# A four-layer graph network on one core: the routed sums moved into the blocks' stage, the last routing's logits behind the first layer, expert weights fetched ahead

### What is the reference?

```
x = x + L0_gnn(ln(x), edges)      # mean over neighbours, two 256x256 layers
x = x + L0_ffn(ln(x))             # 2 of 8 experts for all tokens
x = x + L1_gnn(ln(x), edges)      # GCN, layer norm, relu
x = x + L1_ffn(ln(x))             # each token: 2 of 6 experts, three 256x256 layers
x = x + L2_gnn(ln(x), edges)      # aggregate, then gelu(agg @ W1 + b1) @ W2 + b2, hidden 1024
x = x + L2_ffn(ln(x))             # each token: 2 of 8 experts, hidden 512
x = x + L3_gnn(ln(x), edges)      # graph attention, 4 heads
x = x + L3_ffn(ln(x))             # all 8 experts for all tokens, weights from a softmax
```

```
top_w, top_i = jax.lax.top_k(softmax(relu(x @ rw1 + rb1) @ rw2 + rb2), 2)
routing_weights = softmax(top_w)
combined = jnp.sum(sel * routing_weights[..., None], axis=2)   # sel: rows of the two experts picked
...
w = softmax(mean(x, axis=0) @ Wr + br)                          # L3_ffn; the batch is 1, so w is per token
h = relu(bn(x @ W1[e] + b1)); h = relu(bn(h @ W2[e] + b2)); y = h @ Wo[e] + bo
out = sum over e of y * w[:, e]
```

### What does the change do?

It has four parts. (1) `routed_sum` goes; SP's reads and DVE's sums stand at the end of their streams in the same block as the experts (`routed_blocks`). SP itself waits for the scatters. The reads come as 10 half-blocks of 2 tiles through five buffers that lie in `m.xT`, free there; SP waits for `summed[b - 5]` before it reuses one. DVE waits for its own results after each pick of each half-block, 20 times in all. (2) In g2 SP loads both experts' weights of e2 behind the adjacency tiles, and e2's `load_pair` only raises the semaphore. (3) n10 writes its normed rows to `m.o`, and SP loads e4's first expert's weights into `m.xn` from the start of n10. (4) In e4 PE's first layer of the first block stands ahead of the logits and of the batch norm's transposes, and DVE makes the low parts of all of x ahead of batch norm and softmax.

```diff
@@ phase_norm, sync @@
+            if ahead is not None:
+                for tile, src in ahead:
+                    sp.dma_start(tile, src).then_inc(ahead_in, 16)
+                sp.wait_ge(ahead_in, 16 * len(ahead))
@@ phase_gather, sync, behind the loads of the adjacency tiles @@
+            if ahead is not None:
+                sp.wait_ge(y_low, NB)
+                for tile, src in ahead():
+                    sp.dma_start(tile, src).then_inc(ahead_in, 16)
+                sp.wait_ge(ahead_in, 16 * len(ahead()))
@@ routed_blocks @@
+        HB, SB = NT // 2, 5
...
+        pairs = m.xT[:, :, :].rearrange("p k n -> p (k n)").rearrange("p (b u q d) -> p b u q d", b=SB, u=2, q=2)
@@ routed_blocks, sync @@
                 stages(weights, nothing, nothing, nothing)
+                for u in range(YB):
+                    sp.wait_ge(y_put[u], 16 * RT * len(range(u, NBK, YB)))
+                for b in range(HB):
+                    whole = min(2, N // P - b * 2)
+                    if b >= SB:
+                        sp.wait_ge(summed[b - SB], 1)
+                    for u in range(2):
+                        row = u * NP + b * 2 * P
+                        sp.dma_start(pairs[:, b % SB, u, 0:whole, :],
+                                     r.pair_y[row:row + whole * P, :].rearrange("(t p) d -> p t d", p=P)).then_inc(got[b], 16)
...
@@ routed_blocks, vector (the loop of routed_sum is removed) @@
                 stages(weights, turn, layer, last)
-            for b in range(NB):
-                dve.wait_ge(got[b], 64 if b == NB - 1 else 32)
-                for u in range(2):
-                    for t in range(b * TB, (b + 1) * TB):
...
-                    if u == 0:
+                own = Steps(dve, own_sem)
+                for b in range(HB):
+                    dve.wait_ge(got[b], 64 if b == HB - 1 else 32)
+                    for u in range(2):
+                        for q in range(2):
+                            t = b * 2 + q
+                            R = first if t == NT - 1 else P
+                            own.step(dve.scalar_tensor_tensor(m.x[0:R, t, :], pairs[0:R, b % SB, u, q, :], pair_w[0:R, u, t:t + 1],
+                                                              m.x[0:R, t, :], ALU.mult, ALU.add))
                         dve.wait_ge(own_sem, own.n)
+                    dve.sem_inc(summed[b], 1)
@@ phase_experts, load_pair @@
-                for i in range(NL):
-                    eng.dma_start(w_sb[i][:, u, :, :], mats[i](e)).then_inc(w_in[u], 16)
+                if isinstance(e2, int) and not picked and u < loaded:
+                    eng.sem_inc(w_in[u], 16 * NL)
+                else:
+                    for i in range(NL):
+                        eng.dma_start(w_sb[i][:, u, :, :], mats[i](e)).then_inc(w_in[u], 16)
@@ phase_experts, tensor @@
-            if dense:
-                pe.wait_ge(r_loaded, 32)
...
-                mm.then_inc(logits_made, 1)
-            if bn is not None:
-                pe.wait_ge(bn_in, 16 * 5 * NH)
...
-                pe.wait_ge(bn_dve, 1)
...
             layer0(0, 0)
             if dense:
+                pe.wait_ge(r_loaded, 32)
...
+                mm.then_inc(logits_made, 1)
+                pe.wait_ge(bn_in, 16 * 5 * NH)
...
+                pe.wait_ge(bn_dve, 1)
                 pe.wait_ge(w_ready, 1)
@@ phase_experts, vector @@
                 x_rest(0)
                 low_weights(dve, 0, 0, 0, first_low)
+            for b in range(0 if picked else 1, NB):
+                x_rest(b)
             if bn is not None:
...
                 dve.tensor_copy(m.wd[:, :, :], L).then_inc(w_ready, 1)
-            for b in range(0 if picked else 1, NB):
-                x_rest(b)
@@ program @@
-            lambda: phase_gather(nc, m, "g2", m.xn, "keep"),
+            lambda: phase_gather(nc, m, "g2", m.xn, "keep",
+                                 ahead=lambda: [(v[:, u, :, :], w(u)) for v, w in zip(weight_views(m, [FH]), mats2) for u in range(2)]),
...
-            lambda: phase_norm(nc, m, "n10", m.x, m.xn, m.xT),
+            lambda: phase_norm(nc, m, "n10", m.x, m.o, m.xT, ahead=[(v[:, 0, :, :], w(0)) for v, w in zip(weight_views(m, [256, 256]), mats3)]),
```

More of the change, by code:

```diff
@@ L652, in phase_counts, with phase_norm @@
         prepare(nc, m, mats, all_stored)
-def phase_norm(nc, m, name, src, out, outT=None, gamma=None, beta=None, scale=None, finish=None, kept=None, twice=False):
+def phase_norm(nc, m, name, src, out, outT=None, gamma=None, beta=None, scale=None, finish=None, kept=None, twice=False,
+               ahead=None):
     sem = nc.alloc_semaphore
@@ L767, in _, with phase_gather @@
                         mm.then_inc(turned, 1)
-def phase_gather(nc, m, name, y, kind, w=None, w_self=None, bias=None, gamma=None, beta=None, kept=None):
+def phase_gather(nc, m, name, y, kind, w=None, w_self=None, bias=None, gamma=None, beta=None, kept=None, ahead=None):
     sem = nc.alloc_semaphore
@@ L1390, in routed_blocks @@
         h_parts = [[sb(f"h{i}_{s}", [P, 2, FT[i], RB], F32R) for s in ("high", "low")] for i in range(NH)]
+        HB, SB = NT // 2, 5
+        got = [sem(f"{name}_got{b}") for b in range(HB)]
+        summed = [sem(f"{name}_summed{b}") for b in range(HB)]
+        own_sem = sem(f"{name}_sum")
+        first = N - (NT - 1) * P
+        pairs = m.xT[:, :, :].rearrange("p k n -> p (k n)").rearrange("p (b u q d) -> p b u q d", b=SB, u=2, q=2)
         x_rows, y_rows = sb("x_rows", [P, XB, RT, D]), sb("y_rows", [P, YB, RT, D])
@@ L1405, in _ @@
                 stages(weights, nothing, nothing, nothing)
+                for u in range(YB):
[8 more added lines that the diff above has]
+                                     r.pair_y[row:row + whole * P, :].rearrange("(t p) d -> p t d", p=P)).then_inc(got[b], 16)
+                        if whole < 2:
+                            row += whole * P
+                            sp.dma_start(pairs[0:first, b % SB, u, whole, :], r.pair_y[row:row + first, :]).then_inc(got[b], 16)
             @block.gpsimd
@@ L1544, in _ @@
                 stages(weights, turn, layer, last)
[L1547 to L1554, removed]
-            for b in range(NB):
-                whole = min(TB, N // P - b * TB)
-                for u in range(2):
-                    row = u * NP + b * BLK
-                    sp.dma_start(pairs[:, u, b * TB:b * TB + whole, :],
-                                 pair_y[row:row + whole * P, :].rearrange("(t p) d -> p t d", p=P)).then_inc(got[b], 16)
-                    if whole < TB:
-                        row += whole * P
-                        sp.dma_start(pairs[0:first, u, NT - 1, :], pair_y[row:row + first, :]).then_inc(got[b], 16)
-        @block.vector
-        def _(dve):
-            own = Steps(dve, own_sem)
-            for b in range(NB):
-                dve.wait_ge(got[b], 64 if b == NB - 1 else 32)
-                for u in range(2):
-                    for t in range(b * TB, (b + 1) * TB):
-                        R = first if t == NT - 1 else P
-                        ins = dve.scalar_tensor_tensor(m.x[0:R, t, :], pairs[0:R, u, t, :], pair_w[0:R, u, t:t + 1],
-                                                       m.x[0:R, t, :], ALU.mult, ALU.add)
-                        own.step(ins)
-                    if u == 0:
```

33 lines of the change are left out of this document (17 added, 16 removed).

### What does the profiler show before the change?

How to read it: one execution, slowest core, us unless ns; L and a number is a source line. 1 busy time by engine, 2 the same in 40 slices (tenths; PEclk the granted TensorE clock), 3 DMA queues, 4 the chain that set the end, 5 groups by cost and what they waited for, 6 DMA issues and landing times. The chain is left out here.

```text
span 2480.2 us, 38997 instructions
## 1 busy us (share of the span) xinstructions
PE 1941.6 (78%) x12631; PEld 1564.9 (63%) x12632; DVE 1519.1 (61%) x2808; ACT 1130.5 (46%) x2105; POOL 367.5 (15%) x319
## 2 busy tenths in 40 slices
PE   4888888949649659829795499644999995999997
PEld 2455554539625348704594499624988884788886
DVE  7997772454555356650335555377999995555554
ACT  0468882125221148610443277423443442566674
POOL 1000000000100037700000477422000000001010
PEclk9999999969869869959897599866999996899999
DMA  1235554210033136543101355321333220000001
GB/s 52 95 139 210 209 208 153 78 35 1 5 124 113 36 109 194 154 167 128 35 1 49 124 168 170 109 75 52 96 103 101 75 73 28 2 26 13 26 13 42
DMA packets 135056, 222.59 MB, mean 90 GB/s; under 512 B 18237, under 2 KB 100669, under 8 KB 134771
## 3 DMA queue, kind: packets, MB, share of 16 engines
q1 hardware_dynamic: 124775, 192.62, 23.0%
q0 software_dynamic: 10128, 27.93, 3.6%
HBM read 146.26 MB, written 74.24 MB: 89 GB/s over the span
## 5 line engine op out<-in xcount | busy, mean ns | idle before, releaser
L877 PE MATMUL g_ps<-g_at,g_y 128*128 128x512 f16 x1170 | 261.7, 384 | 125.5 <-DMA g_at<-counts_t_high 119.9
L2024 DVE TENSOR_TENSOR e_h_low<-x_feat,e_h_high 128x512 fp32r<-128x512 f32 (+1 forms) x240 | 169.5, 709 | 233.7 <-ACT e_h_high L1862 233.7
L877 PEld LDWEIGHTS g_ps<-g_at,g_y 128*128 128x128 f16 x1170 | 115.3, 99 | 266.6 <-DMA g_at<-counts_t_high 121.1
L2318 DVE SCALAR_TENSOR_TENSOR att_masked<-dinv_row,att_thr,x_feat 128x512 fp32r<-128x512 f32 x400 | 276.8, 747 | 9.2 <-PEq L2150 3.0
L1861 ACT ACTIVATE x_feat<-e_hps,e_b 128x512 f32<-128x512 f32 (+1 forms) x240 | 177.7, 741 | 209.8 <-issue 99.6
L2426 PE MATMUL att_ps<-att_xl_parts,att_masked 128*128 128x260 f32 x1600 | 244.3, 291 | 22.3 <-DVE att_masked L2318 20.9
L2426 PEld LDWEIGHTS att_ps<-att_xl_parts,att_masked 128*128 128x128 f32 x1600 | 211.0, 189 | 40.6 <-DVE att_masked L2318 32.4
L478 DVE TENSOR_TENSOR hot_key<-o_tok,dinv_row x240 | 195.7, 816 | 0.0
L526 PE MATMUL count_ps<-hot_key,hot_lo 128*128 x960 | 178.6, 311 | 18.4 <-DVE hot_key L478 14.5
L1771 PE MATMUL e_yps<-e_w_high,e_h_high 128*128 128x256 f32 (+1 forms) x640 | 183.0, 286 | 2.2 <-DVE e_h_low L2024 2.2
L1771 PE MATMUL e_yps<-e_w_high,e_h_low 128*128 128x256 f32 (+1 forms) x640 | 181.7, 284 | 0.0
(11 more groups left out here) (481 smaller groups left out, 4725.5 us busy)
## 6 DMA issues: line engine op xcount, KB each, us to landing
g_at<-counts_t_high SPq DMA_DIRECT2D x12, 2560.0 KB
x_feat<-counts_high SPq DMA_DIRECT2D x40, 640.0 KB, 4.1
e_w_in<-in_L_ffn_W SPq DMA_DIRECT2D x35, 512.0 KB, 3.8
e_w_in<-in_L_ffn_expert_w SPq DMA_DIRECT2D x56, 256.0 KB, 3.8
counts_t_high<-turn_high SPq DMA_DIRECT2D x20, 640.0 KB, 4.6
counts_t_low<-turn_low SPq DMA_DIRECT2D x20, 640.0 KB, 5.9
counts_high<-count_row SPq DMA_DIRECT2D x20, 640.0 KB, 2.9
counts_low<-count_row SPq DMA_DIRECT2D x20, 640.0 KB, 4.1
```

Of the source, the lines that this page charges most:

```text
L877: pe.matmul(ps[:, k, :], y2[:, part, s, k * P:(k + 1) * P], at[:, b % 2, :, s, :], start=(s == 0 and part == 0), stop=False, skip_group_ch ...
L2024: dve.tensor_tensor(h_parts[i][1][:, v % 2, f, 0:w], h_sb[i][:, f, 0:w], h_parts[i][0][:, v % 2, f, 0:w].bitcast(F32), ALU.subtract).then_ ...
L2318: dve.scalar_tensor_tensor(S[:, n % RING, :], EL[:, it % 2, u - 1, :], thr[:, t, h:h + 1], A[:, t, :], ALU.is_gt, ALU.mult).then_inc(maske ...
```

### What were the times without the change?

| | |
|---|---|
| median of 3 runs | 2481.78 us (2480.57 to 2483.63) |
| the profiled execution | 2481.93 us, of which its span is 2480.2 us |
| PE busy | 1941.6 us, 78% |
| PE weight loads | 1564.9 us, 63% (beside PE) |
| DVE busy | 1519.1 us, 61% |
| ACT busy | 1130.5 us, 46% |
| POOL busy | 367.5 us, 15% |
| TensorE clock, mean | 0.89 of full speed |
| DMA | 222.59 MB, mean 90 GB/s |

### What did the forecast say?

PE, busy for 78% of the span, bounds the kernel; only seams where PE waits can move. Terms -7.9 - 8.7 - 4.7 + 7.2 = -14.1 take 2481.93 to 2467.8, against the median 2467.7; 8 in 10: 2459.5 to 2476.

### Did it help?

Run time went down by 0.55%.

The changed kernel runs in 2469.08 us (median of 5, 2467.17 to 2471.57); the one before in 2481.78 (5 runs by then, 2480.57 to 2485.43). The ratio is 0.9945, 95% interval 0.9931 to 0.9960: faster by 12.7 us where 14.1 were forecast. The profiled execution took 2469.37 us with a span of 2467.6, 12.6 less than before, at a mean clock of 0.89 as before.

The account below looks back on a forecast made before the run.

Parts of the forecast that it names:

- The first landing: Start of the routed sums in e1 and e3: the first half-block takes 4.1 us to arrive, bounds 4.0 and 5.6.
- the stall of DVE between the sums: Routed sums in e1 and e3: DVE waits for no reads between the sums, counted as nothing.
- the ring of five: Routed sums' five buffers: they don't hold DVE up if reads land in 4 us; buffers are free 7.4 us early.
- The waits: Routed sums: 20 DVE waits on its own results, 0.12 us each, with ten signals at 0.02; sums take 18.6 us.
- The worst bound for part 1: Routed sums of e1 and e3 together: at worst the change there gives -8.4 us.
- The way to the routing weights: e4, first layer ahead of the logits: the logits end at 2110.7, 2.8 us later than 2107.89.
- The bias products and transposes: e4, behind the softmax up to the loop: all 40 bias products at low clock, 22.5 us against 18.1, +4.4.
- the step that I trust least: The clock in e4: 33 logits fast in 3.7 us, 47 low in 10.1, then all bias products low.
- a first layer without a rise: Rival in e4: first layer ends before the clock rises, 5.1 us, logits 17.2; 3.9 later, total 2471.6; chance 0.15.
- the high clock through all the logits: Rival in e4: logits take 8.8 us in place of 13.8, e4 loses 2.2, total 2462.7; chance 0.17.

Follow-up runs that it names:

- e4: Not a run: the kernel's phase with logits, batch norm and softmax before its loop; its seam took 65.4 us in the kernel before, 73.0 in the changed kernel.
- sep_block: The changed kernel with the same routed sums moved to a block of their own behind the experts' block: 2489.98 us, ratio 1.0022 to the kernel before.
- part1_alone: The kernel before with only the first part of the change, the routed sums inside the experts' block: 2469.89 us, ratio 0.9944 to the kernel before.
- two_ahead: The changed kernel with at most two half-blocks of reads under way at once: 2476.2 us, ratio 0.9973 to the kernel before.
- sum_chain: The changed kernel with each add waiting for the add before last, half-block signal on its last add: 2465.21 us, ratio 0.9919 to the kernel before.
- no_e2: The changed kernel with e2's weights loaded in e2 again instead of ahead in g2: 2473.61 us, ratio 0.9957 to the kernel before.
- no_n10: undo_pe with n10 writing to its old tile and e4 loading its first weights itself: 2465.29 us, ratio 0.9921 to the kernel before.
- undo_order: The changed kernel with the old order of both PE and DVE in e4: 2465.1 us, ratio 0.9918 to the kernel before.
- undo_pe: The changed kernel with only PE's old order in e4, DVE's low parts still early: 2463.09 us, ratio 0.9909 to the kernel before.
- warm: The changed kernel with 24 unused dense products added in e4 before PE's wait for the routing weights: 2466.89 us, ratio 0.9938 to the kernel before.
- e3: Not a run: the kernel's second routed phase; from POOL's wait to the last sum 31.4 us in the kernel before, 23.4 in the changed kernel.

### Why was the prediction right, step by step?

**Part 1, predicted -7.9 and -8.7, measured -6.1 and -8.0.** The mechanism (the DRAIN goes beside the sums, at unchanged length) is shown by sep_block, the size by part1_alone. The first landing was 3.4 us where I took 4.1, a gain. The term that was mis-sized is the stall of DVE between the sums, which I put at nothing ("no wait of DVE between them"): I priced the ring of five and the first half-block, and forgot that ten reads go out at once. The wait for the second half-block cost 1.9 and 0.9 us in this profile; that it comes from sharing the DMA engines with three later half-blocks is likely and not shown (two_ahead). The waits were dearer too: a half-block took 1.93 us where I took 1.86, since a wait with its signal is nearer to 0.17 than to 0.12 us (sum_chain). The worst bound for part 1 was added up wrongly; with 5.6 and 20.8 us it is -9.2 and not -8.4, which changes no chance.

**Part 2, predicted -4.7, measured -4.4,** shown by no_e2.

**Part 3, predicted 0,** and 0 in the timeline of no_n10, with the logits first.

**Part 4, predicted +7.2, measured +7.6 in the profile and 6.7 (undo_order) by the ratios.** The sum was right, its terms were not. The way to the routing weights was predicted +2.8 and took +5.3: the first layer started 3.1 us later in its phase than the logits had, not 1.65 (POOL's low parts took 3.56 us, not 2.51, since DVE's low parts of x, moved ahead, ran beside them; undo_order, where they don't, has 2.58, and undo_pe, where they do, 3.57; the rest is that ACT began e4 18.93 us after n10's first row in place of 18.38, which profiles without part 3 show too), and the high clock lasted 2.3 us into the logits, not 3.7. The bias products and transposes were predicted +4.4, all low, and took +2.4, since the clock rose for 3.4 us among them. In three of the six profiles of this order they were all low, 22.9 us to the loop where the prediction had 22.5; in the other three the clock was high for a part, as here. So the first error is in about equal parts the late start and the clock's moment in the logits, and the second is the clock's moment alone, which I had named as the step that I trust least. That they cancel, +2.5 against -2.0, is luck. Over the six profiles e4 cost 6.9 to 11.1 us against the kernel before. Of the rivals, a first layer without a rise occurred in two of the six (no_e2 and sum_chain), but there the logits began on the high clock and took 14.0 us, not 17.2; the high clock through all the logits occurred in none, 11.97 us being the shortest.

The total, too, is nearer than its terms: part 1 brought 2.5 us less than forecast and e2's clock, which is in no term, 1.3 more.

What I did not ask is whether a part should be kept by itself: the forecast had part 4 as a loss, and it is one.

### What carries over to other kernels?

Before an `nc.Block()` ends, look which queue drains longest and put the next work of the other engines inside the block: here 8 to 9 us of POOL's DRAIN were hidden twice, and the two phases ended 6.1 and 8.0 us sooner; with the same sums behind the block's end (sep_block) they ended 1.7 and 2.1 us later than before. An early start of dense work is worth nothing if the chain that sets the end, here the logits and the softmax, is queued behind it. A wait for the instruction just issued cost DVE 0.12 to 0.17 us each time here; let it look two instructions back.

### What did the runs show of the hardware that I had not expected?

- The clock's moments differ between executions of the same stretch of code: in e4's new order the logits took 11.97 to 15.00 us over seven profiles (the six of the table and warm), and in the old order, where the logits were low in all, the bias products took 13.46 to 16.14. The whole seam differs by 4.2 us in the new order and 2.7 in the old, so a single profile of it is good to 3 or 4 us.
- POOL's two low parts of weights take 3.48 to 3.57 us with DVE's tensor_tensor beside them (undo_pe and all profiles of the new order among them) and 2.50 to 2.58 without (the kernel before, undo_order, part1_alone).
- POOL's DRAIN behind its indirect DMAs takes 8231 ns in e1 and 8885 in e3 in all thirteen profiles, to the nanosecond, whether the other engines idle or read and add beside it. What it waits for is not shown.
